# Macaron block on one core: three norms moved between the attention's quads, and the last unit's bands moved to ACT's queue

## Chip, cores and metric

One of the cores of a Trainium2 chip runs the whole program in one launch. The metric is the device time of that launch in microseconds (us); lower is better. The engines are PE (matrix multiplications), DVE (vector), ACT (activations), POOL (GpSimd) and SP (here it only issues DMAs).

## What is computed

The input x is (4, 1024, 128) in fp32: four batches of 1024 tokens. Three residual steps follow each other, each on the normalized x:

```python
x = x + 0.5 * ffn(layernorm(x))
x = x + attn(layernorm(x))
x = x + 0.5 * ffn(layernorm(x))
```

`ffn` normalizes again (root mean square, `rms_w`), scores 8 experts with `gate_w`, takes the best one for each token, and computes `silu(xn @ W1[e] + b1[e]) @ W2[e] + b2[e]`, times the softmax score of that expert. `attn` has 16 heads and looks back over a window of 64 tokens:

```python
strain = disp_win - disp[:, :, :, None, :]
bond   = gelu(strain @ W_strain + rel_emb @ W_pos) @ W_bond
damage = sigmoid(gelu(strain @ W_dmg + b_dmg) @ W_dmg_out + b_dmg_out)
weights = softmax(where(cmask, bond - 10 * damage, -inf))
out = einsum(weights, windows of x @ W_val) @ W_cproj
```

## The kernel before

x stays in SBUF as `X`, 32 tiles of 128 tokens. The program has three stages, and each engine has its instructions written out in one order by hand; semaphores tie the engines together.

**First FFN (phase 0).** `norm` gives normalized tokens in `UID`, with a column for the token's number. PE turns them (`turn`) and multiplies by the gate (`gate_matmuls`), DVE finds each token's expert and its place among the sorted tokens (`route_shift`, `route_pick`, `route_score`, `route_sums`, `route_ends`, `route_places`, `route_experts`), POOL scatters the rows into `sorted_tokens` in DRAM (`scatter`, L513), SP loads sorted tiles back, and a loop over sorted tiles runs one expert on each: PE turns and multiplies, DVE adds the bias, ACT does silu, PE multiplies down, DVE adds the second bias, POOL scatters the result (`outputs`, L522). In it every engine works on tiles c-1 to c+2 at step c.

**Attention.** There are 8 units, u = 2b + hh: batch b and half hh of the heads. A unit has 16 quads m of four window offsets. In each quad POOL makes the damage differences (L539) and DVE the bond differences (`difference`, L905), ACT puts a gelu on each (L601 and L607), and PE sums them over the hidden columns with `WSEL` (L1200). After every fourth quad ACT takes a tanh and DVE makes the logits (`logits`, L914). Two buffers each for damage and bond carry the work from quad to quad. The softmax, the weights and the output of the unit before, v = u - 1, run inside unit u as small steps, `task(m, ...)` on DVE and `piece(m, ...)` on PE, one behind each quad: maxima, exponentials, the values, denominators and their reciprocals, the weights' skew through DRAM (SP: `skew`, L420 and L424; then `bands`, 16 writes at L435 and 4 reads at L448), the numerators (`out_rows`, L930), the projection and the addition to X (`add_x`, L937, at m = 12 and 15).

**Second FFN (phase 1).** Its tokens come in two groups. Group 1 is batches 0 to 2 (24 tiles, with padding 32 sorted tiles), whose X is ready when the last unit's quads end. Group 2 is batch 3 (8 tiles, with padding 16), whose last half is only added inside the expert loop. Behind the last quad DVE does the end of the softmax of unit 7, three norms and the route of group 1. The loop of 48 sorted tiles then runs `for c in range(-2, 49)`, and constants say at which step the remains are done: `NUMERATORS`, `CPROJ` and `ADD_X` (last unit's output; in `ADD_X[1]` batch 3's norm), `TURN`, `GATE`, `SHIFT`, `RANK`, `ROUTE` (batch 3's gate and route) and `SCATTER_LATE` (POOL's eight scatters).

What the change touches: `norm` (L715 to L746: moments L719 and L723, root L728 to L742, apply L745), the DVE program behind the last unit (L1042 to L1053), `evacuate` on ACT (L566), `turn` and `gate_matmuls` on PE (L1103, L1111), `denominators` (L1251, in the banks `MX`), `scatter` on POOL, the weights', biases' and bands' order on SP, and the constants above. The end of DVE's program before the loop reads:

```python
dve.wait_ge(flat_written, 16 * (UNITS - 1))
for b in range(B - 1):
    norm(2, b, True)
    if b == 0:
        task(2, 0, UNITS - 1, B - 1)
route(1)
for m in range(3, 10):
    task(m, 0, UNITS - 1, B - 1)
```

## Time and profile before

| what | us |
|---|---|
| runs | 1545.52, 1548.86, 1552.69 |
| median | 1548.86 |
| the profiled execution | 1545.71 |
| its span | 1543.9 |
| PE busy | 1078.8 (70%) |
| DVE busy | 1107.0 (72%) |
| ACT busy | 1080.5 (70%) |
| POOL busy | 1058.8 (69%) |

The span is what the trace covers, from the first to the last instruction of one execution. The mean granted clock of PE over it is 0.911 of full speed. The busy shares are means over the three stages, which have different limits: the units run from about 261 to 1257 us, the stretch from the last quad to the first expert tile from 1257 to 1367, the last 48 tiles from there to the end. A row of the timeline gives start, duration, engine, line, operation, `out<-in` with the shape of one, the count, and in brackets how long the engine was idle before it and which engine's result ended that.

### The profile page before, as it was taken

Reading aid. Unit: us, or ns where it says so; the run is one execution under the profiler, and the core shown is the slowest. Engines: PE = TensorE matmul, PEld = TensorE weight load, DVE = VectorE, ACT = ScalarE, POOL = GpSimd, SP = SyncE. Lnnn points to the kernel's source line nnn. Section 1 sums busy time; section 2 is a strip of 40 time slices with the busy share of each in tenths; the row PEclk is TensorE's granted clock in tenths of the full one; section 3 lists DMA queues with packets and bytes.
Section 4 is the critical chain, followed back from the end, with each engine's and each line's share of the span. In section 5 each row is a group of like instructions: output and inputs, shape, how many; then the busy total and the mean of one; then the engine's idle time right before and its main releaser. Section 6 shows DMA issues by size and latency. Waiting matters only on the chain.

```text
span 1543.9 us, 23675 instructions
## 1 busy us (share of the span) xinstructions
PE 1078.8 (70%) x8994; PEld 538.0 (35%) x8995; DVE 1107.0 (72%) x1729; ACT 1080.5 (70%) x511; POOL 1058.8 (69%) x293
## 2 busy tenths in 40 slices
PE   5149943666768787877876886877787775168974
PEld 4126632111323323323322432332332344146653
DVE  7514457777897897987989789789798876325534
ACT  1014412999999989989999999998999961023431
POOL 0443312999899889979989989978998930612342
PEclk9999975999999889999999999989999996579987
DMA  9111151000353236037036134323604735941132
GB/s 317 36 46 51 50 204 57 1 0 0 108 75 93 73 67 136 1 110 140 26 110 110 56 110 74 92 72 68 136 1 116 159 116 172 140 98 32 42 96 87
DMA packets 131750, 134.24 MB, mean 87 GB/s; under 512 B 74553, under 2 KB 110786, under 8 KB 130370
## 3 DMA queue, kind: packets, MB, share of 16 engines
q1 hardware_dynamic: 126786, 122.83, 32.7%
q0 software_dynamic: 4864, 10.00, 2.2%
q8 instruction: 72, 1.18, 0.3%
q14 instruction: 28, 0.23, 0.1%
HBM read 76.36 MB, written 56.44 MB: 86 GB/s over the span
## 4 chain that ended last, share of the span: by engine, by line
POOL 42%; PE 19%; ACT 14%; issue 11%; DVE 10%; DMA 3%; SPq 1%; DVEq 0%; POOLq 0%; ACTq 0%
POOL A L539 39%; ACT A L601 6%; ACT A L607 6%; PE CT L1136 6%; PE ACC L1157 4%; POOL sorted_tokens L513 2%; PE ACC L1150 2%; DVE LT L745 1%; DMA band<-R 1%; DVE A L905 1%; DVE X L876 1%; PE ACC L1200 1%; DVE A L719 1%; PE MX L1251 1%; DVE RD L975 1%
## 5 line engine op out<-in xcount | busy, mean ns | idle before, releaser
L539 POOL TENSOR_TENSOR A<-DPAD 128x4092 f32<-128x4092 f32 (+5 forms) x96 | 691.9, 7228 | 71.1 <-PE ACC L1200 70.7
L1200 PE MATMUL ACC<-A,WSEL 128*32 128x512 f32 (+15 forms) x4032 | 505.2, 617 | 184.4 <-ACT A L601 154.8
L905 DVE SCALAR_TENSOR_TENSOR A<-SPAD,PCOL,CT 128x1022 f32<-128x1022 f32 (+15 forms) x504 | 596.9, 1246 | 47.6 <-PE ACC L1200 47.4
L601 ACT ACTIVATE A<-A,BDMG 128x3072 f32<-128x3072 f32 (+15 forms) x128 | 456.2, 3564 | 19.4 <-POOL A L539 18.8
L607 ACT ACTIVATE A<-A 128x3072 f32<-128x3072 f32 (+15 forms) x128 | 444.4, 3472 | 23.2 <-DVE A L905 23.2
L1200 PEld LDWEIGHTS ACC<-A,WSEL 128*32 128x32 f32 x4032 | 114.8, 112 | 461.4 <-issue 217.2
L539 POOL TENSOR_TENSOR A<-DPAD,DNOW 128x3072 f32<-128x3072 f32 (+3 forms) x32 | 218.4, 6825 | 58.9 <-DVE DPAD L889 50.2
L576 ACT ACTIVATE A<-A 128x512 f32<-128x512 f32 x88 | 55.4, 630 | 284.7 <-DVE A L862 284.7
L522 POOL DMA_INDIRECT expert_outputs<-A x88 | 85.3, 970 | 209.0 <-DVE A L869 203.3
L513 POOL DMA_INDIRECT sorted_tokens<-LT,A x64 | 62.3, 974 | 95.8 <-DVE A L828 76.9
L857 DVE TENSOR_SCALAR A<-ACC,COLS 128x128 f32<-128x128 f32 x48 | 16.8, 351 | 85.3 <-PE ACC L1143 80.7
L1136 PE MATMUL CT<-A 128*128 x96 | 57.7, 686 | 16.1 <-DVE A L857 15.8
L1270 PE MATMUL MX<-R,V 64*32 64x128 f32 (+1 forms) x2176 | 65.5, 262 | 2.8
L1251 PE MATMUL MX<-LT,SELROW 128*128 128x512 f32 x128 | 61.4, 625 | 4.1 <-DVE V L967 4.1
L1270 PEld LDWEIGHTS MX<-R,V 64*32 64x32 f32 x2176 | 52.5, 106 | 27.5 <-issue 17.6
L862 DVE TENSOR_TENSOR A<-CT,YT 128x512 f32<-128x512 f32 x88 | 60.0, 681 | 1.8 <-PE CT L1136 1.8
L857 DVE TENSOR_SCALAR A<-MX,COLS 128x128 f32<-128x128 f32 x40 | 14.0, 351 | 65.4 <-PE MX L1143 65.4
L975 DVE RECIPROCAL RD<-MX 128x512 f32<-128x512 f32 x16 | 53.5, 3347 | 7.3 <-PE MX L1251 7.2
L1150 PE MATMUL ACC<-IDENT,A 128*128 128x128 f32 x352 | 55.6, 283 | 1.4 <-ACT A L576 1.4
L914 DVE SCALAR_TENSOR_TENSOR LT<-LT,ACC 128x1024 f32<-128x1024 f32 x32 | 38.6, 1207 | 21.5 <-PE ACC L1200 20.5
L1150 PEld LDWEIGHTS ACC<-IDENT,A 128*128 128x128 f32 x352 | 43.3, 147 | 30.3 <-issue 24.8
L1157 PE MATMUL ACC<-A,SPAD 128*128 x384 | 52.9, 282 | 0.7 <-DVE A L869 0.7
(178 smaller groups left out, 1241.6 us busy)
## 6 DMA issues: line engine op xcount, KB each, us to landing
R<-band SPq DMA_DIRECT2D x32, 1024.0 KB, 7.7
exponentials<-LT SPq DMA_DIRECT2D x8, 2080.0 KB, 6.3
R<-exponentials SPq DMA_DIRECT2D x8, 2048.0 KB, 12.5
band<-R SPq DMA_DIRECT2D x128, 128.0 KB, 6.4
sorted_tokens<-R SPq DMA_DIRECT2D x2, 3096.0 KB, 13.4
A<-sorted_tokens SPq DMA_DIRECT2D x88, 64.5 KB, 1.9
YT<-in_L_ffn_b_dram SPq DMA_DIRECT2D x2, 2048.0 KB, 13.2
LT<-expert_outputs SPq DMA_DIRECT2D x8, 512.0 KB, 5.6
```

The source lines that it names most:

```text
L513: pool.indirect_dma_start(out=xs_d, out_offset=bass.IndirectOffsetOnAxis(POS[:, n:n + 1], 0), in_=UID[:, n, :], in_offset=None).then_inc(s ...
L522: pool.indirect_dma_start(out=ys_d, out_offset=bass.IndirectOffsetOnAxis(XS[t % UNROLL][:, D:D + 1].bitcast(u32), 0), in_=YB[t % 4], in_of ...
L539: pool.tensor_tensor(DQ[m % 2][:, 0:n, lo:T], one, other, ALU.subtract).then_inc(diff_d, 1)
L601: act.activation(quad, quad, ACT.Gelu, bias=BDMG[:, :], scale=-1.0 if negated(m) else 1.0).then_inc(gelu_d, 1)
L607: act.activation(quad, quad, ACT.Gelu).then_inc(gelu_b, 1)
L905: last = dve.scalar_tensor_tensor(BQ[m % 2][:, i, lo:T], SPAD[:, PAD - back:PAD - back + T - lo], PCOL[:, HORIZON - 1 - j:HORIZON - j], SP ...
L1136: pe.matmul(CT[:, k * BANK:(k + 1) * BANK], XST[k], W1F[ph][:, bass.ds(e_up * FF, FF)], start=True, stop=True).then_inc(up_done, 1)
L1150: last = pe.transpose(ACC[0][:, at:at + P], HS_[ph][k][:, f * P:(f + 1) * P], IDENT[:, :])
L1157: last = pe.matmul(DOWN[ph][k], HST[ph][k][:, f * P:(f + 1) * P], W2F[ph][:, bass.ds(e_down * FF + f * D, D)], start=(f == 0), stop=(f == ...
L1200: last = pe.matmul(sums[32 * q:32 * q + 32, cols], WSEL[:, kind, k, :], src, start=(k == 0), stop=(k == 3), tile_position=(0, 32 * q), ski ...
L1251: last = pe.matmul(MX[half][:, :], SELROW[:, :], LT[hh][:, g, half * BANK:(half + 1) * BANK], start=(g == 0), stop=(g == GROUPS - 1))
L1270: return pe.matmul(MX[bank][32 * q:32 * q + 32, at:at + width], V[keys, blk, q, 16 * r:16 * r + 32], bands[keys, i, 4 * r + q, first:first ...
```

## The change

`norm` is split into `norm_moments_of`, `norm_root` and `norm_apply`. With `NORM_IN = {4: 0, 5: 1, 7: 2}` the second FFN's norms of batches 0, 1 and 2 run on DVE inside units 4, 5 and 7: the moments behind the difference of quad 12, the root behind that of quad 13, the apply behind that of quad 15, each with the `task` that follows that difference ahead of it. They write to a buffer of their own inside `YT`, and `NORMS` is a tile of its own.

Behind the last quad, PE turns the three batches into `CT`, `ACC0` and `CT`, does the three gates in one go, and only then the values and the denominators, which go to `ACC1` instead of `MX`. DVE copies the first turned batch, and does the route in two pieces around the copy of the values; its copies of `WT` (tasks 6 to 9) now stand ahead of the reciprocals (tasks 3 and 4). ACT copies the other two turned batches ahead of the exponentials, and the last unit's bands are issued on ACT's queue, ahead of the silus. SP loads the second FFN's weights and biases earlier, and the biases ahead of the last skew. In the expert loop all steps of batch 3 come earlier.

```diff
-    NUMERATORS, CPROJ = (6, 10), (8, 12)
-    ADD_X, TURN, GATE, SHIFT, RANK, ROUTE = (9, 13), 16, 17, 18, 20, 21
-    SCATTER_LATE = 27
+    NUMERATORS, CPROJ = (2, 4), (4, 6)
+    ADD_X, TURN, GATE, SHIFT, RANK, ROUTE = (5, 7), 9, 10, 11, 13, 14
+    SCATTER_LATE = 17
+    NORM_IN = {4: 0, 5: 1, 7: 2}
...
+        LATE_TURNS = [CT, ACC[0], CT]
...
             for v in range(UNITS - 1):
                 skew(v, v % 2)
-                bands(v)
-
+                bands(sp, v)
+
+            sp.wait_ge(d_used, QUADS * UNITS - 1)
+            load_up(1)
             sp.wait_ge(d_used, QUADS * UNITS)
-            load_experts(1)
-            skew(UNITS - 1, 1)
-            sp.wait_ge(v_done, UNITS)
+            load_down(1)
+            sp.wait_ge(b_used, QUADS * UNITS - 1)
             sp.wait_ge(diff_d, QUADS * UNITS)
             load_biases(1)
-            bands(UNITS - 1)
+            skew(UNITS - 1, 1)
...
+            for b in range(1, B - 1):
+                evacuate(1, b)
             exponentials(UNITS - 1, 1)
-            for b in range(B - 1):
-                evacuate(1, b)
             gate_exponentials(1)
+            bands(act, UNITS - 1)
             for c in range(-2, SORTED[1] + 1):
...
             def norm(r, b, rms):
+                norm_moments_of(r, b)
+                norm_root(r, b, rms)
+                norm_apply(r, b)
...
                     difference(u, m)
                     task(m - 1, hh, v, vb, u, nxt)
+                    if u in NORM_IN:
+                        early = NORM_IN[u]
+                        if m == 12:
+                            dve.wait_ge(x_added, 4 * early + 4)
+                            norm_moments_of(2, early)
+                        if m == 13:
+                            norm_root(2, early, True)
+                        if m == 15:
+                            norm_apply(2, early)
...
+            dve.wait_ge(u_transposed, 2 * B + 1)
+            dve.wait_ge(diff_d, QUADS * (UNITS - 1))
+            dve.tensor_copy(UT[1][0], LATE_TURNS[0][:, :]).then_inc(first_evacuated, 1)
             task(15, 1, UNITS - 2, B - 1)
             logits(UNITS - 1, 1, 3)
             for m in (0, 1):
                 task(m, 0, UNITS - 1, B - 1)
             dve.wait_ge(flat_written, 16 * (UNITS - 1))
-            for b in range(B - 1):
-                norm(2, b, True)
-                if b == 0:
-                    task(2, 0, UNITS - 1, B - 1)
-            route(1)
-            for m in range(3, 10):
+            route_shift(1)
+            route_pick(1)
+            task(2, 0, UNITS - 1, B - 1)
+            route_rest(1)
+            for m in (6, 7, 8, 9, 3, 4):
                 task(m, 0, UNITS - 1, B - 1)
...
-            for m in range(5):
-                piece(m, 0, UNITS - 1, B - 1)
+            pe.wait_ge(tanh_done, 4 * UNITS)
+            turn(2, 1)
+            piece(0, 0, UNITS - 1, B - 1)
+            pe.wait_ge(first_evacuated, 1)
+            turn(2, 2)
+            piece(1, 0, UNITS - 1, B - 1)
+            pe.wait_ge(u_evacuated, B + 1)
             for b in range(B - 1):
-                gate(1, b)
+                gate_matmuls(1, b, 1)
+            piece(2, 0, UNITS - 1, B - 1)
             ranks(1)
-            for m in range(5, 10):
+            pe.wait_ge(logits_ready, 4 * UNITS)
+            for m in (3, 4, 6, 7, 8, 9):
                 piece(m, 0, UNITS - 1, B - 1)
             pe.wait_ge(wt_ready, TB * UNITS)
+            pe.wait_ge(recip_done, 2 * UNITS)
```

Three places show what moved. The first is DVE in unit 7 from quad 12 to the end of the unit. L905 (L954 in the changed kernel) is the bond difference of a quad, L914 (L963) the logits, L930 and L937 (L979 and L986) the previous unit's output and its addition to `X`. Before:

```order
L930 TENSOR_TENSOR RD<-MX,RD 128x512
L914 SCALAR_TENSOR_TENSOR LT<-LT,ACC 128x1024
L905 SCALAR_TENSOR_TENSOR A<-SPAD,PCOL,CT 128x975 x4
L937 TENSOR_TENSOR X<-X,MX 128x512
L905 SCALAR_TENSOR_TENSOR A<-SPAD,PCOL,CT 128x974 x4
L921 TENSOR_REDUCE M<-MX 128x32
L905 SCALAR_TENSOR_TENSOR A<-SPAD,PCOL,CT 128x973 x4
L921 TENSOR_REDUCE M<-MX 128x32
L930 TENSOR_TENSOR RD<-MX,RD 128x512
L937 TENSOR_TENSOR X<-X,MX 128x512
L914 SCALAR_TENSOR_TENSOR LT<-LT,ACC 128x1024
```

With the change, from the moments (BN_STATS, BN_AGGR) to the difference of quad 14, the Newton steps of the root shown once:

```order
L759 BN_STATS NORMS<-X 128x6 x8
L763 BN_AGGR NORMS<-NORMS 128x2 x8
L963 SCALAR_TENSOR_TENSOR LT<-LT,ACC 128x1024
L954 SCALAR_TENSOR_TENSOR A<-SPAD,PCOL,CT 128x975 x4
L986 TENSOR_TENSOR X<-X,MX 128x512
L771 TENSOR_SCALAR NORMS<-NORMS 128x8
L774 TENSOR_SCALAR NORMS<-NORMS 128x8
L776 TENSOR_SCALAR NORMS<-NORMS 128x8
L781 TENSOR_TENSOR NORMS<-NORMS 128x8
L783 SCALAR_TENSOR_TENSOR NORMS<-NORMS 128x8
L785 SCALAR_TENSOR_TENSOR NORMS<-NORMS 128x8
...
L954 SCALAR_TENSOR_TENSOR A<-SPAD,PCOL,CT 128x974 x4
```

The moments now stand ahead of the logits and of quad 13's difference, and the root's twelve operations between quad 13's addition to `X` and quad 14's difference. Units 4 and 5 have the same rows. From there to the end of unit 7:

```order
L970 TENSOR_REDUCE M<-MX 128x32
L954 SCALAR_TENSOR_TENSOR A<-SPAD,PCOL,CT 128x973 x4
L970 TENSOR_REDUCE M<-MX 128x32
L979 TENSOR_TENSOR RD<-MX,RD 128x512
L790 TENSOR_SCALAR YT<-X,NORMS 128x128 x8
L1089 COPY DPAD<-CT 128x1024
L986 TENSOR_TENSOR X<-X,MX 128x512
L963 SCALAR_TENSOR_TENSOR LT<-LT,ACC 128x1024
L970 TENSOR_REDUCE M<-MX 128x32 x2
```

The apply (L790, eight operations) follows the numerators of m = 14; the next row is the copy of the first turned batch out of `CT`, which stands ahead of the addition to `X` and the last logits.

The second place is PE behind the last quad. L1200 is the last reduction, L1228 and L1236 turn maxima, L1244 makes values, L1251 denominators, L1103 turns tokens, L1111 is a gate, L1127 and L1128 the ranks of the route. Before:

```order
L1200 MATMUL ACC<-A,WSEL 32x512 x4
L1228 MATMUL MX<-IDENT,LT 128x128 x8
L1236 MATMUL MX<-IDENT,RD 128x128 x8
L1244 MATMUL MX<-WVAL,YT 128x64 x8
L1251 MATMUL MX<-LT,SELROW 128x512 x8
L1103 MATMUL ACC<-IDENT,LT 128x128 x8
L1111 MATMUL CT<-GATEW,DNOW 128x8 x8
L1103 MATMUL ACC<-IDENT,LT 128x128 x8
L1111 MATMUL CT<-GATEW,A 128x8 x8
L1103 MATMUL ACC<-IDENT,LT 128x128 x8
L1111 MATMUL CT<-GATEW,DNOW 128x8 x8
L1127 MATMUL CT<-A 128x192
```

With the change (the same lines are L1267, L1295, L1303, L1311, L1319, L1167, L1178, L1194 and L1195):

```order
L1369 MATMUL MX<-WC,RD 128x128 x4
L1167 MATMUL CT<-IDENT,YT 128x128 x8
L1284 MATMUL ACC<-CMASK,IDENT 128x64
L1267 MATMUL ACC<-A,WSEL 32x461 x4
L1267 MATMUL ACC<-A,WSEL 32x512 x4
L1167 MATMUL ACC<-IDENT,YT 128x128 x8
L1295 MATMUL MX<-IDENT,LT 128x128 x8
L1167 MATMUL CT<-IDENT,YT 128x128 x8
L1303 MATMUL MX<-IDENT,RD 128x128 x8
L1178 MATMUL ACC<-GATEW,DPAD 128x8 x8
L1178 MATMUL ACC<-GATEW,DNOW 128x8 x8
L1178 MATMUL ACC<-GATEW,SPAD 128x8 x8
```

The turns have moved between the last reductions and the maxima, the gates ahead of the values, and the denominators behind the ranks that the next rows hold.

The third place is ACT behind the last tanh. L621 (L654) are unit 7's exponentials, L566 (L599) the copies of turned batches, L570 (L603) the gate's exponentials, L576 (L609) the silus. Before:

```order
L621 ACT_TABLE_LOAD
L621 ACTIVATE LT<-LT 128x4096
L566 ACTIVATE DNOW<-ACC 128x1024
L566 ACTIVATE A<-ACC 128x1024
L566 ACTIVATE DNOW<-ACC 128x1024
L570 ACTIVATE A<-A 128x192
L576 ACT_TABLE_LOAD
L576 ACTIVATE A<-A 128x512 x2
```

With the change:

```order
L599 ACTIVATE DNOW<-ACC 128x1024
L599 ACTIVATE SPAD<-CT 128x1024
L654 ACT_TABLE_LOAD
L654 ACTIVATE LT<-LT 128x4096
L603 ACTIVATE LT<-LT 128x192
L365 DMA band<-R 64x8x64 x8
L378 DMA R<-band 128x2x1024
L365 DMA band<-R 64x8x64 x4
L378 DMA R<-band 128x2x1024
L365 DMA band<-R 64x8x64 x4
L378 DMA R<-band 128x2x1024 x2
L609 ACT_TABLE_LOAD
```

Two copies have moved ahead of the exponentials, the third is DVE's now, and the 16 writes and 4 reads of the bands (L365 and L378) stand between the gate's exponentials and the table load of the silus.

## Rows read from the trace of the kernel before

**Rows 1.** Windows: stretch, length, busy PE, PEld, DVE, ACT, POOL, PEclk, DMA, GB/s.
```profile
261.00:1257.00 996.00, 755.13 (x7040) 296.82 (x7040) 836.63 (x773) 956.85 (x310) 906.74 (x128) 0.95 0.33 75
1257.00:1367.00 110.00, 42.03 (x173) 31.06 (x170) 51.83 (x172) 8.57 (x7) 23.51 (x25) 0.60 0.78 172
1362.00:1372.00 10.00, 8.09 (x17) 3.92 (x18) 2.47 (x6) 1.74 (x3) 0.00 (x0) 0.50 0.16 45
```

**Rows 2.** Timeline of ACT behind the last quad: start, us, operation, [idle before].
```profile
1269.15 3.62 ACT L621 ACTIVATE LT<-LT 128x4096 f32<-128x4096 f32 x1 [11.91 <-DVE LT L958]
...
1302.70 1.28 ACT L576 ACT_TABLE_LOAD   x1
...
1367.13 0.63 ACT L576 ACTIVATE A<-A 128x512 f32<-128x512 f32 x1 [63.15 <-DVE A L862]
```

**Rows 3.** Timeline of DVE, the first norm behind the last quad.
```profile
1269.03 1.64 DVE L719 BATCH_NORM_STATS2 A<-X 128x6 f32<-128x128 f32 x8
...
1271.38 0.17 DVE L728 TENSOR_SCALAR A<-A 128x8 f32<-128x8 f32 x1
...
1273.81 2.14 DVE L745 TENSOR_SCALAR LT<-X,A 128x128 f32<-128x128 f32 x8
```

**Rows 4.** Timeline of DVE in unit 4, about quads 13 and 14.
```profile
858.49 1.22 DVE L914 SCALAR_TENSOR_TENSOR LT<-LT,ACC 128x1024 f32<-128x1024 f32 x1 [1.54 <-PE ACC L1200]
...
864.79 4.64 DVE L905 SCALAR_TENSOR_TENSOR A<-SPAD,PCOL,CT 128x974 f32<-128x974 f32 x4
```

**Rows 5.** Timeline of ACT in unit 4, the bond gelu of quad 14.
```profile
871.35 3.45 ACT L607 ACTIVATE A<-A 128x3896 f32<-128x3896 f32 x1
```

**Rows 6.** Timeline of DVE, constants built during group 0's scatter.
```profile
62.54 0.24 DVE L695 TENSOR_SCALAR WSEL<-COL,ITF 128x32 f32<-128x32 f32 x1
62.81 0.41 DVE L697 TENSOR_SCALAR WSEL<-WSEL,A 128x32 f32<-128x32 f32 x1
```

**Rows 7.** Timeline of POOL, the same stretch.
```profile
62.27 0.97 POOL L513 DMA_INDIRECT sorted_tokens<-LT,A  x1 [0.30 <-issue]
```

**Rows 8.** Timeline of POOL, end of unit 4 and start of unit 5.
```profile
852.88 21.37 POOL L539 TENSOR_TENSOR A<-DPAD 128x3900 f32<-128x3900 f32 x3
874.21 5.62 POOL L539 TENSOR_TENSOR A<-DPAD,DNOW 128x3072 f32<-128x3072 f32 x1
881.46 14.51 POOL L539 TENSOR_TENSOR A<-DPAD 128x4092 f32<-128x4092 f32 x2 [1.62 <-PE ACC L1200]
```

**Rows 9.** Page, part 5, the reductions on PE.
```profile
L1200 PE MATMUL ACC<-A,WSEL 128*32 128x512 f32 (+15 forms) x4032 | 505.2, 617 | 184.4 <-ACT A L601 154.8
```

**Rows 10.** DMA issues, 1240 to 1375: KB each, median us to landing.
```profile
exponentials<-LT SPq DMA_DIRECT2D x1, 2080.0 KB, 6.3
...
R<-exponentials SPq DMA_DIRECT2D x1, 2048.0 KB, 12.9
```

**Rows 11.** Timeline of SP's queue, bands of the last unit.
```profile
1320.31 6.10 SPq L435 DMA_DIRECT2D band<-R  x8
...
1349.19 8.66 SPq L448 DMA_DIRECT2D R<-band  x2
```

**Rows 12.** Timeline of PE: a gate; the first tile of group 2.
```profile
1291.36 3.58 PE L1111 MATMUL CT<-GATEW,A 128*128 128x8 f32 x16 [1.11 <-ACT A L566]
...
1476.63 0.47 PE L1143 MATMUL ACC<-IDENT,A 128*128 128x128 f32 x1 [9.64 <-DMA A<-sorted_tokens]
```

**Rows 13.** Timeline of DVE, the start of group 1's route.
```profile
1301.54 0.36 DVE L768 TENSOR_REDUCE A<-CT 128x24 f32<-128x192 f32 x1 [10.80 <-PE CT L1111]
```

**Rows 14.** Timeline of POOL, scatters of groups 1 and 2.
```profile
1312.92 0.99 POOL L513 DMA_INDIRECT sorted_tokens<-LT,A  x1 [36.71 <-DVE A L828]
...
1342.30 0.97 POOL L513 DMA_INDIRECT sorted_tokens<-LT,A  x1 [0.30 <-issue]
...
1472.29 0.97 POOL L513 DMA_INDIRECT sorted_tokens<-LT,A  x1 [0.30 <-issue]
```

More of the change, by code:

```diff
@@ L279, in prog, with tokens_of, turned @@
         out_stored = sem("out_stored")
+        def tokens_of(r, b, n):
+            if r < 2:
+                return UID[0][:, b * TB + n, 0:D]
+            return UID[1][:, b * TB + n, 0:D] if b < B - 1 else UID[2][:, n, 0:D]
+        def turned(b, first, width):
+            return YT[:, bass.ds(EARLY + b * T + first, width)]
         def known(u):
@@ L320, in experts_of, with band_slot, bands @@
                 if inside(ph, i, t) and t not in held:
[L321 removed]
+                    held[t] = engine.value_load(EID[ph][0:1, bass.ds(UNROLL * i + t, 1)], min_val=0, max_val=E - 1)
             return held.get(c + 1), held.get(c - 1)
+        def band_slot(v, n):
+            return LTS_BW[n - 2] if v == UNITS - 1 and n >= 2 else BWF[n % 2]
+        def bands(queue, v):
+            for op in ("w0", "w1", "w2", "w3", "r0", "w4", "w5", "r1", "w6", "w7", "r2", "r3"):
+                n = int(op[1])
+                if op[0] == "w":
+                    queue.wait_ge(wt_ready, TB * v + n + 1)
+                    for z in range(P // KEYS):
+                        to = bass.AP(tensor=band_d.tensor, offset=(n * P + z * KEYS) * HH * BANDW,
+                                     ap=[[HH * BANDW + 1, KEYS], [BANDW, HH], [1, HORIZON]])
+                        queue.dma_start(to, WT[n % 4][z * KEYS:(z + 1) * KEYS, :, :]
+                                     ).then_inc(band_written[n % 4], 16)
+                else:
+                    for blk in (2 * n, 2 * n + 1):
+                        queue.wait_ge(band_written[blk % 4], 32 * (2 * v + blk // 4 + 1))
+                    if v == UNITS - 1 and n >= 2:
+                        queue.wait_ge(lts_turned, TB * UNITS)
+                    elif 4 * v + n - 1 > 0:
+                        queue.wait_ge(num_done, 4 * v + n - 1)
+                    if v == 0 and n == 0:
+                        queue.wait_ge(xs_cleared, 32)
+                    queue.dma_start(band_slot(v, n), band_d[2 * n:2 * n + 2].rearrange("i s c -> s i c")
+                                 ).then_inc(bw_loaded[n % 2], 16)
         block = ctx.enter_context(nc.Block())
@@ L1248, in denominators @@
             def denominators(v, hh, half):
+                sums = ACC[1][:, half * BANK:(half + 1) * BANK] if known(v) and v == UNITS - 1 else MX[half][:, :]
                 for g in range(GROUPS):
-                    last = pe.matmul(MX[half][:, :], SELROW[:, :], LT[hh][:, g, half * BANK:(half + 1) * BANK],
+                    last = pe.matmul(sums, SELROW[:, :], LT[hh][:, g, half * BANK:(half + 1) * BANK],
                                      start=(g == 0), stop=(g == GROUPS - 1))
@@ L1392, in unit @@
                     piece(m, hh, v, vb, u, nxt)
+                    if u == UNITS - 1 and m == QUADS - 1:
+                        pe.wait_ge(diff_b, QUADS * UNITS)
+                        turn(2, 0)
                     reduce_bond(u, m)
```

232 lines of the change are left out of this document (115 added, 117 removed).

## Prediction

> **What bounds the kernel now.** I read the table of windows first, to see which engine carries which stage. In the attention units (261 to 1257) ACT is busy 956.85 of 996 us, DVE 836.63 and POOL 906.74 [rows 1]: ACT sets the pace, and what delays a gelu moves the end one for one. From 1257 to 1367 no engine is busy even half the time and the DMAs are at 0.78 [rows 1]: this is a chain of waits, and what counts there is when the first expert tile reaches ACT. That tile's silu starts at 1367.13 after 63.15 us idle [rows 2]. I then read the DMA queues and POOL behind it, and last the units in which new work is put on DVE.
>
> **Part 1, the norms in units 4, 5 and 7.** The three norms leave the stretch behind the last quad, and each costs there: moments from 1269.03 to 1271.38 = 2.35, root from 1271.38 to 1273.81 = 2.43, apply 2.14 [rows 3]. Now they stand between the bond differences that feed ACT. Unit 4 serves as the pattern for all three.
>
> *If nothing else is waited for.* The moments go in front of the logits that start at 858.49 after 1.54 us of waiting [rows 4]. They take 2.35, so the logits slip by 0.8. The root then comes in front of the difference of quad 14, which begins at 864.79 and lasts 4.64 [rows 4]: it begins at 864.79 + 0.8 + 2.4 = 868.0 and ends at 872.7, while ACT wants it for the gelu at 871.35 [rows 5]. That is 1.3 us late in each unit, 4 for the three. The apply and the copy behind it come after quad 15's difference, when DVE has nothing that ACT wants at once; I cost them at 1 us, inside this 4. This is the lower bound.
>
> *If DVE must wait for POOL.* The root's twelve small operations have all their operands in SBUF, the last nine with two inputs there. The differences, logits, copies and reductions of the units read PSUM or one SBUF operand, so the units of the trace hold no such operation, and the price must be bounded. The nearest rows: a tensor_scalar from SBUF to SBUF takes 0.24 on its own, but the one at 62.81 took 0.41 and ended at 63.22, when POOL's scatter of 62.27 + 0.97 = 63.24 ended [rows 6, 7]. Against it, the one at 62.54 took 0.24 inside the same scatter [rows 6, 7]. So a wait of DVE for POOL is there, 0.17 us of it, under an instruction other than the one in question (L539, two SBUF inputs, all of its 7.1 us in SBUF).
> The Trainium skill, page "SBUF — State Buffer", section "Who interferes with whom", says that a VectorE instruction with two SBUF inputs, or a copy or tensor_scalar in a two-port mode, shares a port pair with GpSimd, and that the second to issue blocks until the first has finished; by that rule the root waits for a whole L539, and the sum comes out with the +47 below rather than the +4. The 0.17 us agree with it and the undisturbed row at 62.54 doesn't; no row here shows it for L539.
>
> Upper bound from rows: POOL runs without a gap from 852.88 over three quads, and quad 0 of the next unit from 874.21 to 879.83, and only then waits, 1.62 us, for PE [rows 8]. If each of the twelve operations meets a running L539, the root can't be through before that pause: 879.8 + 2.43 = 882.3. The difference of quad 14 then ends at 886.9 and its gelu starts 15.5 us late [rows 4, 5]. POOL can't run further ahead, since its next buffer comes from gelus that stand behind the late one on ACT. Queued behind the root on DVE are the differences of quads 14 and 15 and two maxima; ACT, then PE and POOL wait for them. In unit 7 there is no next unit, so POOL pauses 5.62 earlier: 9.9. Together 15.5 + 15.5 + 9.9 = 41. A PE that idled so long comes back at half clock, as it does at 0.50 after the long idle at 1362 [rows 1]; a reduction costs 505.2 / 252 = 2.0 us (16 matmuls each) [rows 9], so at half clock a few of them add 0 to 6 a unit. I take 2 a unit, 6 in all. Upper value: +47.
>
> Between +4 and +47 I take **+47**: the unit has POOL busy 91% of the time [rows 1], the root is two-input work for its larger part, and the one delayed row ends exactly with POOL's.
>
> **Part 2, behind the last quad.** Before, the last exponentials start at 1269.15 and end at 1272.77 [rows 2]. The skewed write lands 6.3 later and its read 12.9 after its issue [rows 10]. With 0.6 between them the skewed rows are there at 1272.8 + 6.3 + 0.6 + 12.9 = 1292.5. Yet the band writes start at 1320.31 [rows 11], because PE and DVE stood in the three gates (3.58 of matmuls each [rows 12], with norms, turns and copies) and the route, which begins at 1301.54 [rows 13]. Now the gates come at once and the copies of WT stand ahead of the reciprocals. Two us of turning and copying later, at about 1295, the first band can go. The chain of 16 writes and 4 reads takes 1320.31 to 1349.19 + 8.66 = 1357.85, so 37.5 [rows 11], and now stands on ACT's queue, ahead of the silus: ACT is free at 1332.5. The table load that now comes after it adds 1.28 [rows 2], so the first silu can start at 1333.8 instead of 1367.13: −33.3. The exponentials start about 1 us later for the turn and copy on DVE ahead of the logits: **−32**.
> What is late next is the scatter of group 1. With three gates of 3.58 [rows 12] after 1270 and a route of 1312.92 − 1301.54 = 11.4 [rows 13, 14], it starts by about 1292; 24 scatters at (1342.30 − 1312.92) / 23 = 1.28 are 31 us [rows 14], then a tile's load and its first matmuls: 1333 to 1339. Both ways end together, so the gain is between 25 and 37. The weights' loads on SP start earlier than before and lie beside the units; the biases no longer wait for the values; the last denominators no longer hold MX. I cost these at nothing: SP has over 30 us before the tiles are due, but they share the DMAs with the skew, which is inside the 25.
>
> **Part 3, batch 3 seven to ten tiles earlier.** Before, PE stands 9.64 us for a sorted tile at 1476.63, since the last scatter of group 2 was at 1472.29 [rows 12, 14]. Moving norm, gate, route and scatter ten tiles ahead (some 40 us) removes that wait; the 8 scatters, 10.2 us on POOL, now stand in front of earlier outputs, which have four buffers. Between −5 and −9.6; I take **−8**.
>
> **Sum.** The profiled execution took 1545.71, its span 1543.9, 3.15 under the median of 1548.86. Span 1543.9 + 47 − 32 − 8 = 1550.9; with 1.8 around it 1552.7; on the scale of the median about **1555**.
>
> **Rivals.**
> A, no wait: POOL and DVE run beside each other, as at 62.54. Then +4 instead of +47: 1555 − 43 = 1512. For it: most rows near POOL's work show no delay. Against it: the row at 62.81. Chance 0.28.
> B, a partial wait: each root waits for about one L539 (7.1) and gets in at its end, 21 in place of 47: about 1530. Chance 0.10.
> C, slower: the apply is caught as well. Its eight tensor_scalars come late in quad 15, when POOL is about to fill quads 1 and 2 of the next unit. Each such quad is 14.51 / 2 = 7.26 [rows 8], two are 14.5, and copy_bond and the first difference of the next unit stand behind them on DVE. In units 4 and 5 that is 2 × 14.5 = 29 more: about 1585. It decides when the late apply starts after POOL's next quad; with quad 14 late by 15.5 the two come within 3 us of each other, about 893.5 and 896.3, so I leave it at 0.12.
> That the change doesn't do what it says (bands on ACT held by a late WT copy, so that the tail stays) would leave 1555 + 32 = 1587; it counts with C.
>
> **The numbers.** Forecast 0.50, A 0.28, B 0.10, C 0.12. The forecast's own range is 1540 to 1570 (tail −25 to −37, clock 0 to +18). About 0.5% (7.7 us) is what a measurement of this kernel can tell from no change: faster is below 1541, slower above 1556.6. Within the forecast I put 0.03 faster, 0.25 the same, 0.22 slower. Faster: 0.28 + 0.10 + 0.03 = 0.41; same 0.25; slower 0.22 + 0.12 = 0.34. The range takes in A, B and the forecast: 1505 to 1572.
>
> **What would show it.** In units 4, 5 and 7 after quad 13: a root of 12 rows that takes 2.4 us (A) or ends with a row of L539 some 7 to 15 us later (forecast), and ACT idle for DVE before the gelu of quad 14 by 1 or by 10 to 15. Apply rows of 0.27 each, or one of several us that ends with L539 (C). The first band write at about 1295 after the last exponentials' 1273 (22 us apart, 47 before), on ACT's queue; the first silu some 33 us earlier against the last exponentials; no wait near tile 32 of the second pass. The prediction is wrong if the units' length is as before, if the first silu still waits for a tile or a bias rather than for ACT, or if the tiles behind it run slower.

## The result and the profile after

The changed kernel takes 1561.79 us (median of 4 runs, 1557.94 to 1563.17), the kernel before 1550.02 in the same comparison (4 runs): a ratio of 1.0066, 95% interval 1.0045 to 1.0087. (This ratio and those below are the ones on record; the quotient of the two medians is 1.0076.) The change makes the kernel slower, by 10 us by the ratio and 12 by the medians. The forecast was 1555 with a range of 1505 to 1572. The profiled execution took 1557.94, its span is 1556.1, against 1543.9 before: 12.2 us more, and the three stages of the forecast can be read one by one in it.

The windows of the changed kernel, with the columns of [rows 1]:

```profile
261.00:1298.00 1037.00, 767.94 (x7032) 301.76 (x7032) 889.93 (x880) 956.54 (x309) 906.76 (x129) 0.93 0.35 74
1298.00:1385.00 87.00, 38.80 (x178) 28.25 (x178) 34.73 (x66) 8.65 (x7) 23.27 (x24) 0.64 1.01 196
1385.00:1556.00 171.00, 136.97 (x1032) 103.11 (x1030) 81.11 (x249) 57.47 (x101) 54.46 (x57) 0.92 0.22 64
```

ACT and POOL are busy in the units as long as in [rows 1] (956.54 and 906.76), but the stretch is 41 us longer, and DVE is busy 53 us more. DVE's timeline in unit 4 shows with what:

```profile
860.49 0.68 DVE L986 TENSOR_TENSOR X<-X,MX 128x512 f32<-128x512 f32 x1
861.09 1.71 DVE L771 TENSOR_SCALAR NORMS<-NORMS 128x8 f32<-128x8 f32 x1
862.84 7.00 DVE L774 TENSOR_SCALAR NORMS<-NORMS 128x8 int32<-128x8 int32 x1
869.87 5.55 DVE L776 TENSOR_SCALAR NORMS<-NORMS 128x8 int32<-128x8 int32 x1
875.46 0.17 DVE L781 TENSOR_TENSOR NORMS<-NORMS 128x8 f32<-128x8 f32 x1
...
877.26 4.65 DVE L954 SCALAR_TENSOR_TENSOR A<-SPAD,PCOL,CT 128x974 f32<-128x974 f32 x4
...
888.17 2.14 DVE L790 TENSOR_SCALAR YT<-X,NORMS 128x128 f32<-128x128 f32 x8
```

and POOL's in the same stretch:

```profile
848.43 21.37 POOL L570 TENSOR_TENSOR A<-DPAD 128x3900 f32<-128x3900 f32 x3
869.76 5.63 POOL L570 TENSOR_TENSOR A<-DPAD,DNOW 128x3072 f32<-128x3072 f32 x1
892.76 14.53 POOL L570 TENSOR_TENSOR A<-DPAD 128x4092 f32<-128x4092 f32 x2 [17.36 <-PE ACC L1267]
```

Behind the last quad a tensor_scalar of 8 columns takes 0.17 us [rows 3]. Here the first one ends at 862.80, the second at 869.84, the third at 875.42. POOL's second quad of the three ends at 848.43 + 2 × 7.12 = 862.67, its third at 869.76, the next unit's quad 0 at 875.39. Each of the three waited out the rest of one L570 and got in at its end; POOL's next one began at the same time, and the next tensor_scalar had to wait for that. Then POOL had run as far ahead as its two buffers let it and stood for 17.36 us, and the nine operations behind took 0.17 each. In unit 7, where POOL has no next quad, two tensor_scalars waited and the third did not:

```profile
1279.57 0.17 DVE L776 TENSOR_SCALAR NORMS<-NORMS 128x8 int32<-128x8 int32 x1
```

ACT pays, in units 4, 5 and 7 (its timeline, the bond gelu of quad 14, which stood at 871.35 with no idle time in [rows 5]):

```profile
881.94 3.45 ACT L640 ACTIVATE A<-A 128x3896 f32<-128x3896 f32 x1 [14.45 <-DVE A L954]
...
1025.12 3.45 ACT L640 ACTIVATE A<-A 128x3896 f32<-128x3896 f32 x1 [15.06 <-DVE A L954]
...
1286.26 3.45 ACT L640 ACTIVATE A<-A 128x3896 f32<-128x3896 f32 x1 [9.07 <-DVE A L954]
```

The tail, from ACT's timeline (ACTq rows are DMA issues on its queue):

```profile
1296.39 1.09 ACT L649 ACTIVATE LT<-ACC,BOUTH 128x1024 f32<-128x1024 f32 x1
...
1311.84 3.62 ACT L654 ACTIVATE LT<-LT 128x4096 f32<-128x4096 f32 x1 [6.15 <-DVE LT L1007]
...
1337.55 6.12 ACTq L365 DMA_DIRECT2D band<-R  x8
...
1370.77 9.81 ACTq L378 DMA_DIRECT2D R<-band  x2
1380.66 1.28 ACT L609 ACT_TABLE_LOAD   x1 [63.12 <-DMA band<-R]
1384.94 0.63 ACT L609 ACTIVATE A<-A 128x512 f32<-128x512 f32 x1 [3.00 <-DVE A L911]
```

From the last tanh to the first silu it is 88.5 us, 112.3 before (1254.84 to 1367.13). ACT's table load ends at 1381.94, so the bands on its queue alone would have let the silu start 85.5 us after the tanh; the last 3.00 us are a wait for DVE's result on the first tile. And in the expert loop PE (its timeline) still waits for a tile, less than the 9.64 of [rows 12]:

```profile
1472.94 0.48 PE L1210 MATMUL ACC<-IDENT,A 128*128 128x128 f32 x1 [4.24 <-DMA A<-sorted_tokens]
```

| stage | forecast | measured (profiled executions) |
|---|---|---|
| start to the last tanh | +47 | +41.6 (1254.84 to 1296.39) |
| last tanh to first silu | −32 | −23.7 (112.3 to 88.5) |
| first silu to the end | −8 | −5.6 (176.8 to 171.2) |
| sum | +7 | +12.2 |

### The profile page after: what moved, and what is told of

It is laid out like the page before. It is cut to its first block, busy times and chain, and to the rows that moved or that the text cites. A ratio compares the mean times of both kernels' runs of the same rounds, so it can differ in the third digit from the quotient of the medians.

```text
span 1556.1 us, 23684 instructions
## 1 busy us (share of the span) xinstructions
PE 1086.9 (70%) x8994; PEld 539.7 (35%) x8995; DVE 1143.4 (73%) x1730; ACT 1080.1 (69%) x510; POOL 1058.7 (68%) x294
## 4 chain that ended last, share of the span: by engine, by line
POOL 44%; PE 18%; issue 14%; ACT 11%; DVE 11%; DMA 2%; DVEq 0%; POOLq 0%; SPq 0%; ACTq 0%
POOL A L570 40%; PE CT L1203 5%; ACT A L634 5%; ACT A L640 5%; PE ACC L1224 4%; POOL sorted_tokens L544 4%; PE ACC L1217 2%; PE ACC L1267 2%; DVE A L954 2%; DVE LT L790 1%; DVE X L925 1%; PE MX L1338 1%; DVE NORMS L759 1%; DVE RD L1025 1%; DVE NORMS L774 1%
## 5 line engine op out<-in xcount | busy, mean ns | idle before, releaser
L570 POOL TENSOR_TENSOR A<-DPAD 128x4092 f32<-128x4092 f32 (+5 forms) x96 | 691.7, 7225 | 103.4 <-PE ACC L1267 102.8
L1267 PE MATMUL ACC<-A,WSEL 128*32 128x512 f32 (+15 forms) x4032 | 512.0, 625 | 184.2 <-ACT A L634 149.7
L954 DVE SCALAR_TENSOR_TENSOR A<-SPAD,PCOL,CT 128x1022 f32<-128x1022 f32 (+15 forms) x504 | 597.1, 1247 | 45.5 <-PE ACC L1267 45.2
L640 ACT ACTIVATE A<-A 128x3072 f32<-128x3072 f32 (+15 forms) x128 | 444.4, 3472 | 64.8 <-DVE A L954 64.8
L1267 PEld LDWEIGHTS ACC<-A,WSEL 128*32 128x32 f32 x4032 | 116.2, 113 | 469.6 <-issue 223.5
L570 POOL TENSOR_TENSOR A<-DPAD,DNOW 128x3072 f32<-128x3072 f32 (+3 forms) x32 | 218.3, 6822 | 58.7 <-DVE DPAD L938 50.2
L609 ACT ACTIVATE A<-A 128x512 f32<-128x512 f32 x88 | 55.4, 630 | 217.5 <-DVE A L911 217.5
L1295 PE MATMUL MX<-IDENT,LT 128*128 128x128 f32 x256 | 39.9, 298 | 48.0 <-DVE M L970 28.9
L1203 PE MATMUL CT<-A 128*128 x96 | 56.0, 667 | 16.0 <-DVE A L906 15.5
L544 POOL DMA_INDIRECT sorted_tokens<-LT,A x32 | 31.1, 973 | 49.6 <-DVE A L873 40.2
L1031 DVE COPY R<-MX 128x512 f32<-128x512 f32 x64 | 41.4, 683 | 24.5 <-DMA band<-R 14.8
L1295 PEld LDWEIGHTS MX<-IDENT,LT 128*128 128x128 f32 x256 | 29.6, 150 | 74.3 <-DVE M L970 29.7
L1319 PE MATMUL MX<-LT,SELROW 128*128 128x512 f32 x112 | 54.4, 630 | 0.0
L1217 PEld LDWEIGHTS ACC<-IDENT,A 128*128 128x128 f32 x352 | 42.9, 146 | 29.4 <-issue 22.7
## 6 DMA issues: line engine op xcount, KB each, us to landing
A<-sorted_tokens SPq DMA_DIRECT2D x88, 64.5 KB, 1.9
```

The source lines that it names most:

```text
L544: pool.indirect_dma_start(out=xs_d, out_offset=bass.IndirectOffsetOnAxis(POS[min(g, 1)][:, n:n + 1], 0), in_=UID[g][:, n - FIRST[g], :], i ...
L570: pool.tensor_tensor(DQ[m % 2][:, 0:n, lo:T], one, other, ALU.subtract).then_inc(diff_d, 1)
L640: act.activation(quad, quad, ACT.Gelu).then_inc(gelu_b, 1)
L954: last = dve.scalar_tensor_tensor(BQ[m % 2][:, i, lo:T], SPAD[:, PAD - back:PAD - back + T - lo], PCOL[:, HORIZON - 1 - j:HORIZON - j], SP ...
L1203: pe.matmul(CT[:, k * BANK:(k + 1) * BANK], XST[ph][k], W1F[ph][:, bass.ds(e_up * FF, FF)], start=True, stop=True).then_inc(up_done, 1)
L1217: last = pe.transpose(ACC[0][:, at:at + P], HS_[ph][k][:, f * P:(f + 1) * P], IDENT[:, :])
```

## The experiments

**The roots and applies behind quad 15.** This asks whether the units' loss is POOL's doing or DVE's load: the same work in the place where POOL has no quad left. The three roots become one of 24 columns, twelve operations instead of 36 (that part of the edit is not shown).

```diff
-                        if m == 13:
-                            norm_root(2, early, True)
-                        if m == 15:
-                            norm_apply(2, early)
+                        if u == UNITS - 1 and m == 15:
+                            norm_root(2 * B + B - 1, B - 1, True)
+                            for b in range(B - 1):
+                                norm_apply(2, b)
```

> The moments stay in units 4, 5 and 7, but the three roots (as one of 24 columns) and the three applies stand in unit 7 behind quad 15, when POOL has no quad left. Theory W (the units lost their 41 us because the root's operations waited for L570 on POOL): the units are as long as before the change but for about 0.4 us each, DVE's 9 us behind quad 15 lie for 6 us beside waits, so the time is 1561 - 41 + 3 = about 1523, and ACT is idle for DVE under 1 us before each bond gelu of quad 14. Rival L (the loss is DVE's load in the units, whatever POOL does): the work is the same and moved by at most two units, so the time stays within 15 us of 1561.

Measured: 1519.57 us, ratio 0.9828 (0.9806 to 0.9850). DVE's timeline has the root's three tensor_scalars at 0.17 to 0.18 and 24 applies in 6.24 us; ACT's the gelu of quad 14 with no idle time:

```profile
1250.27 0.17 DVE L777 TENSOR_SCALAR NORMS<-NORMS 128x24 f32<-128x24 f32 x1
1250.55 0.18 DVE L780 TENSOR_SCALAR NORMS<-NORMS 128x24 int32<-128x24 int32 x1
...
1253.65 6.24 DVE L798 TENSOR_SCALAR YT<-X,NORMS 128x128 f32<-128x128 f32 x24
```
```profile
1244.50 3.45 ACT L641 ACTIVATE A<-A 128x3896 f32<-128x3896 f32 x1
...
1254.61 1.09 ACT L650 ACTIVATE LT<-ACC,BOUTH 128x1024 f32<-128x1024 f32 x1
```

The last tanh is at 1254.61, before the change at 1254.84. Theory W holds and L falls. The moments, which stayed in the units, cost nothing that can be seen: ACT's idle time before all bond gelus is 24.5 us, 23.2 before the change.

**Which operations wait.** The kernel of the first run with one more small operation behind quads 9 and 13 of units 1 to 6, a different kind in each unit.

```diff
+                    if 1 <= u <= 6 and m in (9, 13):
+                        arg, root, stp = ARG[:, 0:8], ROOT[:, 0:8], STEP[:, 0:8]
+                        if u == 1:
+                            op = dve.tensor_tensor(stp, root, root, ALU.mult)
+                        if u == 2:
+                            op = dve.scalar_tensor_tensor(stp, root, -0.5, arg, ALU.mult, ALU.mult)
+                        if u == 3:
+                            op = dve.tensor_scalar(stp, root, 0.5, 0.5, ALU.mult, ALU.add)
+                        if u == 4:
+                            op = dve.tensor_copy(stp, root)
...
+                        if u == 6:
+                            op = dve.reciprocal(stp, root)
```

> The kernel with the roots behind quad 15, and in units 1 to 6, behind quads 9 and 13, while POOL runs L570, one more DVE operation on 8 columns of a scratch tile, all operands in SBUF: a tensor_tensor with two inputs (unit 1), a scalar_tensor_tensor with two inputs (2), a tensor_scalar (3), a copy (4), a reduction of 8 to 4 (5), a reciprocal (6). Theory W1 (only operations that can use two ports wait): the tensor_scalar and the copy take up to 7 us and end with a row of L570, the other four about 0.17 us. Theory W2 (two inputs in SBUF wait as well): units 1 and 2 have rows of some us too. Theory W0 (the kind does not matter): all twelve are long. The time is that of the first run plus at most some 20 us.

Measured: 1526.91 (one execution, 0.984 of the kernel before, measured beside it). DVE's timeline behind quad 9 of units 1 to 4; the rows that group the two operations of units 5 and 6 (min/median/max in ns, first and last start); and POOL's timeline about the first two:

```profile
457.38 4.41 DVE L1073 TENSOR_TENSOR NORMS<-NORMS 128x8 f32<-128x8 f32 x1
...
583.47 5.50 DVE L1075 SCALAR_TENSOR_TENSOR NORMS<-NORMS 128x8 f32<-128x8 f32 x1
...
709.92 4.41 DVE L1077 TENSOR_SCALAR NORMS<-NORMS 128x8 f32<-128x8 f32 x1
...
836.04 5.51 DVE L1079 COPY NORMS<-NORMS 128x8 f32<-128x8 f32 x1
```
```profile
L1081 DVE TENSOR_REDUCE NORMS<-NORMS x2: 150/150/151, 964.8 to 996.1; 128x4 f32<-128x8 f32 x2
...
L1083 DVE RECIPROCAL NORMS<-NORMS x2: 193/193/193, 1088.9 to 1119.4; 128x8 f32<-128x8 f32 x2
```
```profile
454.56 7.20 POOL L572 TENSOR_TENSOR A<-DPAD 128x3960 f32<-128x3960 f32 x1 [0.80 <-PE ACC L1292]
...
581.75 7.20 POOL L572 TENSOR_TENSOR A<-DPAD 128x3960 f32<-128x3960 f32 x1 [2.33 <-PE ACC L1292]
```

457.38 + 4.41 = 461.79, POOL's quad ends at 461.76; 583.47 + 5.50 = 588.97, POOL's at 588.95. W2 holds: two inputs in SBUF wait as a tensor_scalar and a copy do, a reduction and a reciprocal with one input do not, though POOL's quad (L572 in this kernel) was running at all four of their starts. So had POOL not stood still, the nine operations of the root would, by this, have waited too. The second lesson is in the time: eight rows of 1.7 to 5.5 us, 29 us in all, moved the kernel by little, since ACT's idle time before its bond gelus rose from 24.5 us (first run) only to 31.0. The page's group of these gelus in the first run, then here:

```profile
L641 ACT ACTIVATE A<-A 128x3072 f32<-128x3072 f32 (+15 forms) x128 | 444.3, 3471 | 24.5 <-DVE A L962 24.5
```
```profile
L642 ACT ACTIVATE A<-A 128x3072 f32<-128x3072 f32 (+15 forms) x128 | 444.6, 3473 | 31.0 <-DVE A L963 31.0
```

A single wait of this size behind a quad lies for the most part in DVE's slack; the change's two or three in a row don't.

**Access patterns.** The change's own places, with the root's three tensor_scalars reading 9 columns as 3 by 3 and writing them as 9, and the applies reading 129 columns as 3 by 43.

```diff
-                dve.tensor_scalar(ARG, MOMENTS[:, :, 1], slope, base, ALU.mult, ALU.add)
+                dve.tensor_scalar(ARG, by_threes(MOMENTS[:, 0, 1:2], 2), slope, base, ALU.mult, ALU.add)
...
+                        to = UID[1][:, b * TB + t, 0:D + 1]
+                        tokens = window(X[:, b * TB + t, 0:1], [[43, 3], [1, 43]])
```

> Everything stands where the change put it; only the access patterns of the root's three tensor_scalars (9 columns read as 3 by 3 and written as 9) and of the 24 tensor_scalars of the applies (129 columns read as 3 by 43) are such that input and output do not split alike. Theory W1 (a tensor_scalar between SBUF tiles waits for POOL only where it can use two ports): root rows of about 0.2 us each, units 1 to 2 us longer than before, time about 1515 to 1520. Theory W2 (any DVE operation with all operands in SBUF waits for a running L570, the nine with two inputs too): the root ends only when POOL pauses, 41 us in the units as with the change, time 1555 to 1590. Rival L (load): 1561.

Measured: 1557.63, ratio 1.0071 (1.0048 to 1.0095). DVE's timeline in unit 4 shows the same three waits:

```profile
863.05 1.72 DVE L776 TENSOR_SCALAR NORMS<-NORMS 128x9 f32<-128x9 f32 x1
864.80 7.02 DVE L779 TENSOR_SCALAR NORMS<-NORMS 128x9 int32<-128x9 int32 x1
871.85 5.55 DVE L781 TENSOR_SCALAR NORMS<-NORMS 128x9 int32<-128x9 int32 x1
```

The pattern as written makes no difference. Whether it reached DVE in that form, or as one row of 9, the trace does not show, so this leaves W1 open for the tensor_scalars alone; that two inputs wait as well is settled by the run above.

> As the run before, but the applies keep the change's form. If W1 holds, the root no longer stops POOL, so the eight tensor_scalars of the apply meet the next unit's quads in units 4 and 5: each waits for the end of a quad, up to the two quads that POOL can run ahead, 10 to 15 us in each unit, rows of L790 up to 7 us, time 1535 to 1550. If W2 holds, as with the change, about 1561. If a tensor_scalar of 128 columns does not wait, 1515 to 1520.

With the applies in the change's form again, one execution took 1553.88. Since the root waited as before, POOL stood when the applies came, and they did not wait (333 to 347 ns each, as the applies far from POOL's quads take). The price of rival C was not measured by it.

**The bands' queue.** The first run with the last unit's bands on SP.

```diff
             skew(UNITS - 1, 1)
+            bands(sp, UNITS - 1)
...
-            bands(act, UNITS - 1)
```

> The first run of this call with the last unit's bands back on SP's queue, between the last skew and the tile loads. Theory Q (both queues share the DMAs, so the band chain takes its 43 us on either, and only the tile loads are held behind it): first silu 0 to 5 us later, time 0 to 5 us over the first run. Rival A (ACT's queue makes the bands start earlier): they wait for DVE's copies of WT in both, so a band start later by more than 2 us would be needed; then 8 us or more.

Measured: 1526.69, ratio 0.9872 (0.9851 to 0.9894) against 0.9828, 7 us more. SP's timeline:

```profile
1300.41 6.24 SPq L366 DMA_DIRECT2D band<-R  x8
...
1330.69 10.27 SPq L379 DMA_DIRECT2D R<-band  x2
1341.01 3.88 SPq L444 DMA_DIRECT2D A<-sorted_tokens  x8
```

The chain takes 40.6 us here, 39.3 on ACT's queue, and starts 21.1 after the exponentials' end, 21.3 there: the queue changes neither. The tile loads stand behind the bands on SP (the first is issued at 1341.01, at the bands' end), and the first silu comes 95.2 us after the tanh instead of 87.2. Q's mechanism, at a price above its 5 us.

**The loop's numbers.** The first run with the old constants.

> The kernel with the roots behind quad 15, with the old numbers of the expert loop (batch 3's norm, gate, route and scatter seven to ten tiles later). If the earlier numbers are worth what was forecast, 5 to 9.6 us longer than the run with the new ones (1520), that is 1525 to 1529, with a wait of PE for a tile of about 9 us near tile 32. If that wait had gone by itself with the other edits, within 2 us of 1520.

Measured: 1529.13, ratio 0.9862 (0.9838 to 0.9886). First silu to end is 177.7 us, 171.3 with the new numbers in the first run (171.7 and 171.6 in the next two runs, which were measured together with this one), and PE (its timeline) waits 9.83 us for its tile, 4.55 with them:

```profile
1456.87 0.47 PE L1218 MATMUL ACC<-IDENT,A 128*128 128x128 f32 x1 [9.83 <-DMA A<-sorted_tokens]
```

Part 3 is worth some 6 us in the loop (5 us by the two ratios, whose intervals overlap).

**Two orders on DVE.** The third apply behind the logits, and the reciprocals ahead of the WT copies:

```diff
-                            for b in range(B - 1):
-                                norm_apply(2, b)
+                            norm_apply(2, 0)
+                            norm_apply(2, 1)
...
             logits(UNITS - 1, 1, 3)
+            norm_apply(2, 2)
```

> The kernel with the roots behind quad 15, but the apply of batch 2 (8 rows, 2.1 us) behind the last logits instead of ahead of them. If the logits are held by the applies (they start 4 us after the last reduction), the exponentials come 1 to 2 us earlier and the time falls by 1 to 2 us against 1520; if the scatter of group 1 sets the first tile, its gate of batch 2 comes later and the time stays or rises by 1 to 2.

```diff
-            for m in (6, 7, 8, 9, 3, 4):
+            for m in (3, 4, 6, 7, 8, 9):
                 task(m, 0, UNITS - 1, B - 1)
```

> The kernel with the roots behind quad 15, with the last unit's reciprocals on DVE ahead of the copies of WT, as before the change. The two rows take 6.6 us after the denominators. If the order was worth something, the first band write starts 3 to 6 us later and the time rises by that; if the reciprocals end before the skewed rows land, 0 to 1 us.

Measured: ratios 0.9813 (0.9784 to 0.9842) and 0.9821 (0.9794 to 0.9849), neither to be told from 0.9828. The exponentials came 0.7 us earlier with the late apply, and the first silu no earlier; with the reciprocals first the first band write came 21.05 us after the exponentials' end, 21.3 in the first run. Neither order is seen to set the tail.

**What sets the first tile.** Two runs: the last two band reads behind the first eight tile loads on SP, and the same with half the scatters.

```diff
+                if n == UNROLL:
+                    for k in range(2):
+                        sp.wait_ge(bw_loaded[k], 16 * (2 * (UNITS - 1) + 1))
+                    bands(sp, UNITS - 1, BAND_STEPS[-2:])
...
-            bands(act, UNITS - 1)
+            bands(act, UNITS - 1, BAND_STEPS[:-2])
```

> The kernel with the roots behind quad 15, with the last two band reads on SP's queue behind the first eight tile loads instead of on ACT's queue ahead of the silus. Theory P (with the bands on ACT the first tile's load lands late, 9 us instead of 4, because it shares the DMAs with the last two reads, and ACT is held by their issue): the first silu comes 4 to 8 us earlier against the last tanh (87 us now), the time falls by 3 to 8 us, a ratio to the kernel before of 0.978 to 0.981 against 0.983. Rival S (the scatter of group 1 alone sets the first tile): first silu within 1.5 us of 87, same ratio. If the numerators of step 4 then wait for their band, part of the gain is lost in the loop.

Measured: 1516.86, ratio 0.9800 (0.9776 to 0.9825). ACT's queue is through with the bands at 1328.86 already, and ACT then stands 13.14 us for DVE; the first silu is 87.5 us after the tanh, 87.2 in the first run. Rival S. ACT's timeline:

```profile
1343.29 0.63 ACT L616 ACTIVATE A<-A 128x512 f32<-128x512 f32 x1 [13.14 <-DVE A L925]
```

> The kernel with the last two band reads on SP, with only 12 of the 24 scatters of group 1 (the tokens of 12 tiles are left out of the second FFN). If the scatters set the first tile (POOL's 24 in a row take 31 us and SP loads when the last has landed), the first silu comes 10 to 15 us earlier against the last tanh, at 73 to 78 instead of 87.5. If the bands set it through ACT's queue (free at 74 after the tanh there) or through the shared DMAs, it comes under 5 us earlier. The scatters' share in the DMAs: if the band chain is stretched by them, its twelve band writes behind the first read take 2 us or more less.

Measured: 1504.22 (one execution, with 12 tiles' tokens left out); the first silu is 72.8 us after the tanh (1333.53 − 1260.70):

```profile
1333.53 0.63 ACT L616 ACTIVATE A<-A 128x512 f32<-128x512 f32 x1 [2.00 <-DVE A L925]
```

Twelve scatters less, 15.3 us on POOL, bring the silu 14.7 us forward, while the times behind the last scatter stay (9.3 us to SP's load and 9.5 from there to PE, 9.0 and 9.2 with all 24). So with the last reads on SP the scatter of group 1 sets the first tile, and neither the bands nor ACT's queue. In the changed kernel, with all bands on ACT's queue, that queue was free only 3.0 us ahead of the silu and is the next limit. The four band writes behind the first read took 4.20 us to issue instead of 9.44, the four behind the second 7.47 instead of 7.82.

**The scatters of batch 3 between outputs.** First on the run above with the last reads on SP, then alone.

```diff
+                    if parts > 1 and n > FIRST[g] and (n - FIRST[g]) % 2 == 0:
+                        t = SCATTER_LATE + (n - FIRST[g]) // 2 - 1
+                        outputs(1, t, t + 1)
...
-            scatter(2)
-            outputs(1, SCATTER_LATE, SORTED[1])
+            scatter(2, 4)
+            outputs(1, SCATTER_LATE + 3, SORTED[1])
```

> The run before, with POOL's eight scatters of batch 3 issued two at a time between the outputs of steps 17 to 20 instead of all eight ahead of them. Theory B (PE's wait of 4.2 to 4.5 us in the second half of the loop comes from outputs queued behind the eight scatters, since a tile's buffer is only loaded again when its output is stored): the wait falls under 1.5 us and the loop from the first silu to the end is 2 to 5 us shorter than 171. Rival G (the tile waits for the scatter's landing): the wait stays or grows, since the last scatter is later.

Measured: 1514.59, ratio 0.9795 (0.9773 to 0.9817). No wait of PE for a tile over 1.5 us is left, and the loop takes 166.0 us instead of 171.8. Theory B. By the time it is not to be told from 0.9800; in the profiled execution the first silu came 1.3 us later.

> The kernel with the roots behind quad 15 and the bands on ACT as the change has them, with the eight scatters of batch 3 two at a time between outputs. By the profile of the run with both edits the loop should be 166 instead of 171 us and the time about 5 us under 0.983 of the kernel before, a ratio near 0.980. If the gain of the loop was an accident of one execution, 0.982 to 0.984.

Measured: 1513.84, ratio 0.9792 (0.9776 to 0.9809), the loop 166.2 us; PE's wait (its timeline) is down to

```profile
1437.46 0.33 PE L1221 MATMUL ACC<-IDENT,A 128*128 128x128 f32 x1 [1.56 <-DMA A<-sorted_tokens]
```

This is the best of both ideas: the change with its roots and applies behind quad 15 and batch 3's scatters in pairs is 2.1% faster than the kernel before.

## Why the prediction was right, and where it was off

**Part 1, the wait of DVE for POOL: right.** The forecast was a gelu 15.5, 15.5 and 9.9 us late; it was 14.45, 15.06 and 9.07. The root was through at 877.23, 1.8 us after POOL's pause began at 875.39, as the upper bound had it (pause, then the rest of the root). The picture behind the bound was rougher than what happened: it left open how the twelve operations meet POOL, and it was three operations that waited out three quads (in unit 7 two), not twelve held until the pause. Rival B had an operation get in at a quad's end too, but counted one quad for the whole root. The bound was reached because POOL ran out of quads before the root ran out of operations. The 6 us for PE's half clock were too much: one reduction of 16 took 3.48 us instead of 1.84 after the pause (PE at 885.45, granted clock 0.60 from 885 to 890), but the idle time of ACT before its bond gelus, all of it for DVE, rose by 64.8 − 23.2 = 41.6 us, which is all that the units lost. The page's group of these gelus (busy, mean ns | idle before, releaser), before the change:

```profile
L607 ACT ACTIVATE A<-A 128x3072 f32<-128x3072 f32 (+15 forms) x128 | 444.4, 3472 | 23.2 <-DVE A L905 23.2
```

and with it:

```profile
L640 ACT ACTIVATE A<-A 128x3072 f32<-128x3072 f32 (+15 forms) x128 | 444.4, 3472 | 64.8 <-DVE A L954 64.8
```

That the wait for POOL is the cause is shown by the first run, which did this work elsewhere and lost none of it, together with the rows above that end with POOL's quads.

**The row at 62.81.** The row was no accident. The trace of before has the same 0.41 us under the scatter ahead of it and the one behind it (DVE's timeline):

```profile
61.54 0.41 DVE L697 TENSOR_SCALAR WSEL<-WSEL,A 128x32 f32<-128x32 f32 x1
...
64.09 0.41 DVE L697 TENSOR_SCALAR WSEL<-WSEL,A 128x32 f32<-128x32 f32 x1
```

Each ends within 0.03 us of its scatter's end, and in the changed kernel it is the other of the two lines that is long there, so it goes with POOL's instruction and not with DVE's line. The row at 62.54, in the earlier part of its scatter, was no counter-evidence for this case: POOL's instruction was of another kind. The Trainium skill's rule (page "SBUF — State Buffer", section "Who interferes with whom") that the second to issue blocks for the whole instruction agrees with 7.00 us here, and so does its list: copy, tensor_scalar and two inputs wait (4.41 to 5.51 us), a reduction doesn't (0.15 us). Rival A, at 0.28, was too likely for that.

**Rival C** did not come. Its point was whether the apply starts after POOL's next quad: the eight rows started at 888.17 and ended at 890.31, POOL began at 892.76. That is 4.6 us from start to start, where the forecast had 2.8.

**Part 2, the tail: right in kind, too large in size.** Exponentials 1.1 us later after the tanh (forecast 1); from their end to the first band 22.1 us (forecast 22, 47.5 before). The step that failed is "a tile's load and its first matmuls: 1333 to 1339", the end of the scatter branch, with the landing of the last scatter. POOL's 24 scatters ended at 1358.78 in the changed kernel; SP could load 12.0 us later, the tile was at PE another 9.8 later, and the silu 4.3 after that. The rows of POOL's, SP's and PE's timelines, in that order:

```profile
1357.82 0.96 POOL L544 DMA_INDIRECT sorted_tokens<-YT,LT  x1 [0.30 <-issue]
```
```profile
1370.83 4.41 SPq L443 DMA_DIRECT2D A<-sorted_tokens  x8
```
```profile
1380.60 0.45 PE L1210 MATMUL ACC<-IDENT,A 128*128 128x128 f32 x1 [31.88 <-DMA A<-sorted_tokens]
```

That is 26.2 us where the forecast had 10 to 16. The scatters themselves ended 62.4 us after the tanh, 6 earlier than forecast, so that some 4 to 10 us of the excess reach the silu. In the kernel before, the landing was hidden behind the bands on SP, and the load, issued at 1357.90, was at PE 4.9 us later, while the last band reads drained (busy share of the DMAs 0.73 from 1360 to 1365, then 0). PE's timeline:

```profile
1362.79 0.45 PE L1143 MATMUL ACC<-IDENT,A 128*128 128x128 f32 x1 [31.98 <-DMA A<-sorted_tokens]
```

The change put both beside bands in flight (a share of 1.30 and 1.21 from 1370 to 1380, as the profile counts it). That this traffic is what makes the load long is argued from these shares; no run separates it.

The other branch was too short in the forecast as well: the band chain grew from 37.5 to 43.0 us, and by itself would have let the silu start at 85.5 us after the tanh instead of the forecast 80. The two branches end 3.0 us apart, as "both ways end together" had it, with the scatter's last. So one of the prediction's own signs of being wrong came: the first silu waits for a tile rather than for ACT, for 3.00 us. The size is not firm: the two runs with other access patterns, which keep the changed kernel's order behind the last quad, have the first silu 85.1 and 83.1 us after the tanh, with 22.7 and 20.8 us where the profiled execution has 26.2. The chain goes more with the chip that a run was taken on than with its edit (38.7 to 40.8 us in four runs on one chip, 44.2 to 45.1 in four on another); why isn't settled.

**Part 3: right in sign, and the wait did not go.** "Removes that wait" was wrong: 4.24 of 9.64 us stayed. Its cause was named in the same sentence and priced too low: the eight scatters stand ahead of outputs, a tile's buffer is loaded again only when its output is stored, and PE runs dry. Issued in pairs between outputs they left waits of 1.19 and 1.56 us.

The three errors (5 us too much, 8 and 2 too little) left the sum 5 us low; that they cancel in part is luck. The range held the time. Of the chances, "slower by over 0.5%" (0.34) came true by the ratio (0.66%), though its interval (0.45% to 0.87%) reaches a little below that bound. Half of the chance lay on the mechanism that happened, and its two large terms of opposite sign made its sign a matter of their sizes.

## What to carry to other kernels

Before work is moved to an idle stretch of DVE, ask what POOL runs there. In these runs a DVE operation of 8 columns with two inputs in SBUF, or a copy or tensor_scalar between SBUF tiles, waited for POOL's running tensor_tensor (two inputs in SBUF, 7.1 us) to end, and the next such operation waited again. A single one may fit into slack; a chain of them cost one POOL instruction each until POOL itself ran dry. And when a branch of a tail is shortened, price the next one to its end, landing and load included, under the traffic that it will then share.
